# Edge-count windows built one ahead and placed singly, four PSUM banks for query and value, low parts on GpSimd, and one branch for the neighbour sums

**Profile.** How to read it: one execution, slowest core, us unless ns; L and a number is a source line. 1 busy time by engine, 2 the same in 40 slices (tenths; PEclk the granted TensorE clock), 3 DMA queues, 4 the chain that set the end, 5 groups by cost and what they waited for, 6 DMA issues and landing times.

```text
span 564.6 us, 9983 instructions
## 1 busy us (share of the span) xinstructions
PE 492.2 (87%) x3589; PEld 367.9 (65%) x3589; DVE 330.7 (59%) x755; ACT 250.6 (44%) x525; POOL 145.1 (26%) x132
## 2 busy tenths in 40 slices
PE   2879887998997999799699995997999978989792
PEld 2767555775664557466499994665999957866541
DVE  4778776352696984766264536643333376437776
ACT  4877423002733225434243564433335467733343
POOL 1550113000204801102232793001321223304312
PEclk9999999797998999999799999998999968999997
DMA  8501020200100100202200001000000295000014
GB/s 249 158 2 74 1 75 1 76 0 1 53 23 12 66 1 1 75 1 76 77 0 1 1 1 54 1 1 2 2 0 0 78 371 224 1 1 2 1 53 129
DMA packets 5247, 27.46 MB, mean 49 GB/s; under 512 B 1036, under 2 KB 1161, under 8 KB 3544
## 3 DMA queue, kind: packets, MB, share of 16 engines
q1 hardware_dynamic: 5208, 26.92, 13.6%
HBM read 24.36 MB, written 2.56 MB: 48 GB/s over the span
## 4 chain that ended last, share of the span: by engine, by line
PE 67%; DVE 17%; ACT 9%; issue 5%; DMA 1%; DVEq 0%; POOL 0%; SPq 0%; ACTq 0%
PE ps L458 41%; PE ps L617 16%; PE ps L443 5%; DVE stage L1528 2%; PE ps L512 1%; DVE r L1133 1%; PE ps L440 1%; PE ps L709 1%; DVE stat L1155 1%; ACT wslot L761 1%; DVE offsets L1118 1%; DVE late L1133 1%; DVE r L1598 1%; ACT late L869 1%; DVE late L1134 1%
## 5 line engine op out<-in xcount | busy, mean ns | idle before, releaser
L458 PE MATMUL ps<-r,wslot 128*128 128x250 f16 x840 | 101.2, 283 | 6.8 <-DVE r L1133 6.8
L458 PEld LDWEIGHTS ps<-r,wslot 128*128 128x128 f16 x840 | 85.1, 102 | 21.3 <-DVE r L1133 8.2
L617 PE MATMUL ps<-late,r 125*128 (+1 forms) x800 | 90.9, 276 | 8.2 <-issue 8.2
L617 PEld LDWEIGHTS ps<-late,r 125*128 125x128 f16 x800 | 79.3, 99 | 20.1 <-issue 9.2
L1657 POOL TENSOR_TENSOR wslot<-stage,wslot 128x2048 f16<-128x2048 f32 x8 | 33.6, 4202 | 195.6 <-ACT wslot L761 195.6
L458 PE MATMUL ps<-wslot,r 128*125 128x512 f16 x300 | 76.3, 407 | 4.0 <-DVE late L1134 4.0
L458 PEld LDWEIGHTS ps<-wslot,r 128*125 128x125 f16 (+1 forms) x300 | 41.7, 146 | 30.6 <-issue 8.0
L458 PE MATMUL ps<-wslot,late 128*125 128x512 f16 x240 | 56.1, 387 | 6.1 <-DVE late L1438 5.9
L772 ACT ACTIVATE late<-ps 125x500 f16<-125x500 f32 x25 | 14.7, 587 | 94.0 <-PE ps L443 94.0
L1678 POOL TENSOR_TENSOR late<-ohs,late 128x250 f16<-128x250 f32 x40 | 25.7, 652 | 105.2 <-ACT late L934 105.2
L458 PE MATMUL ps<-late,wslot 128*128 x480 | 51.5, 269 | 0.0
(11 more groups left out here) (181 smaller groups left out, 724.1 us busy)
## 6 DMA issues: line engine op xcount, KB each, us to landing
late<-in_tv SPq DMA_DIRECT2D x2, 4096.0 KB, 17.5
x<-in_x SPq DMA_DIRECT2D x5, 448.0 KB
out<-r SPq DMA_DIRECT2D x10, 224.0 KB
stage<-in_w_up SPq DMA_DIRECT2D x2, 1024.0 KB, 5.2
stage<-in_w_down SPq DMA_DIRECT2D x2, 1024.0 KB, 4.8
stage<-in_w_lin SPq DMA_DIRECT2D x1, 1024.0 KB, 6.0
stage<-in_w_k SPq DMA_DIRECT2D x1, 1024.0 KB, 4.7
stage<-in_w_q SPq DMA_DIRECT2D x1, 1024.0 KB, 4.8
```

What stands on the lines that cost most here:

```text
L458: last = nc.tensor.matmul(out, stat_(hs, b), mov(hm, b), start=start and n == 0, stop=stop and n == 3 * blocks - 1)
L617: last = nc.tensor.matmul(bank("t", m), u_nat[layer][:, p, h, m * 128:(m + 1) * 128], counts(h)[:, chunk], start=(start and h == 0 and p = ...
```

**Old kernel.**

| | before |
|---|---|
| median of 3 runs | 569.9 us (565.73 to 571.92) |
| profiled execution, its own time | 566.45 us |
| its span in the trace | 564.6 us |
| PE busy | 492.2 us (87%) |
| PEld busy | 367.9 us (65%) |
| DVE busy | 330.7 us (59%) |
| ACT busy | 250.6 us (44%) |
| POOL busy | 145.1 us (26%) |
| mean granted clock of TensorE | 0.946 |

**Task.**

```python
def gnn(x, src, dst):
    x = prelu(x @ lin_W.T + lin_b, lin_a)
    for l in range(2):
        agg = segment_sum(x[src], dst, num_segments=n)
        h = prelu((x + agg) @ conv_W1[l].T + conv_b1[l], conv_a[l])
        h = h @ conv_W2[l].T + conv_b2[l]
        x = relu(batch_norm(h) * bn_gamma[l] + bn_beta[l])
    return x

def mix(x):
    q, k, v = split(x @ w_qkv)             # 8 heads of 64
    q, k = softmax(q, over features) / 8, softmax(k, over nodes)
    out = (q @ (k.T @ (v / N))) @ w_out + b_out
    return layer_norm(out) * ln_scale

def ffn(x):
    g = (relu(x @ gfc1_w.T + gfc1_b) @ gfc2_w.T + gfc2_b).mean(over nodes)
    W1m, W2m = W1 + sum(g[e] * tv_W1[e]), W2 + sum(g[e] * tv_W2[e])   # b1, b2 alike
    return layer_norm(x + relu(x @ W1m.T + b1m) @ W2m.T + b2m) * lng + lnb

xn = layer_norm(x)
x = x + gnn(xn, src, dst) + mix(xn)
return x + ffn(layer_norm(x))
```

**Modification.** Windows, banks, low parts, branch and orders.

- A window is no longer tied to the chunk loops. The first up layer takes 4 windows, key 6 (after every third product), value 10 and mix 5. In the key stage VectorE builds a window three products ahead of TensorE's use of it; in the first up layer TensorE uses it two tiles after VectorE built it.
- Query and value products rotate over four PSUM banks (0 to 3, the new family "z") in place of two.
- The low parts of the linear layer's output (20 tiles of 128x250) are made by GpSimd and no longer by VectorE. GpSimd's low parts of a weight are made in four instructions of 512 columns in place of one of 2048.
- TensorE takes one branch on `is_rare`, which holds both graph layers whole; before it branched once for the second matrix and once in each layer. The addition of the identity to the counts is finished ahead of the test.
- In the expert stage ScalarE makes the high parts of the merged weights at other points between the hidden tiles, and GpSimd makes two low parts of hidden tiles ahead of its work on the second bias. The output goes in units of tiles (0,1), (2,3), (4,5), (6,7), (8), (9) in place of five pairs.

```diff
-WINDOWS = {"up0": 1, "k": 1, "v": 2, "mix": 1}
-UP_LAG, FIRSTS_AT = 5, 2
+WINDOWS = {"up0": 4, "k": 6, "v": 10, "mix": 5}
+UP_LAG, FIRSTS_AT, K_EVERY = 6, 2, 3
...
+    "z": [("qv", 2 * T, "dve", 0)],
+    "n": [("m", KB, "dve", 1), ("mix", T, "dve", 0), ("ffn2", T, "dve", 0)],
     "t": [("lin", 20, "act", 0), ("k", 20, "dve", 0), ("agg0", 20, "act", 0), ("down0", 20, "act", 0),
...
-RING = {"n": 2, "t": 4, "x": 2, "y": 2}
-
-BANKS_FROM = {"qv": ("t", "k", 17), "agg0": ("n", "mix", 9), "ffn2": ("t", "ffn1", 9)}
+RING = {"z": 4, "n": 2, "t": 4, "x": 2, "y": 2}
+
+BANKS_FROM = {"qv": ("t", "k", 17), "m": ("z", "qv", 17), "agg0": ("n", "mix", 9), "ffn2": ("t", "ffn1", 9)}
...
+UNITS = [(0, 1), (2, 3), (4, 5), (6, 7), (8,), (9,)]
...
-            if phase in BANKS_FROM and slot < 2:
-                family, last, uses = BANKS_FROM[phase]
-                wait_done(pe, family, last, uses + slot)
+            if phase in BANKS_FROM:
+                source, last, uses = BANKS_FROM[phase]
+                if slot < min(RING[family], RING[source]):
+                    wait_done(pe, source, last, uses + slot)
...
             for j in range(J):
                 for m in range(KB):
                     product("k", KB * j + m, m, weight("k"), m, xn_t, slice(j * CH, (j + 1) * CH))
-                    if KB * j + m:
-
-                        windows("k", *divmod(KB * j + m - 1, KB), KB)
-            windows("k", J - 1, KB - 1, KB)
+                    done = KB * j + m
+                    if done and done % K_EVERY == 0:
+                        window("k", done // K_EVERY - 1)
             wait_weight(pe, "q")
 
             for i, (kind, t) in enumerate(QV):
                 if (kind, t) == ("v", 0):
                     wait_weight(pe, "v")
-                natural_tile("qv", xn_t, weight(kind), t, i)
+                natural_tile("z", "qv", xn_t, weight(kind), t, i)
                 if kind == "q" and KN_LAG <= t < Q_FIRST:
                     pe.wait_ge(k_exp, KB)
                     for u in (2 * (t - KN_LAG), 2 * (t - KN_LAG) + 1):
                         flip_tile_to_nat("x", "kn", k_t, u)
                 if kind == "v" and t:
-                    windows("v", (t - 1) // 2, (t - 1) % 2, 2)
-            windows("v", HT - 1, 1, 2)
-
-            wait_done(pe, "n", "qv", 2 * T)
+                    window("v", t - 1)
+            window("v", T - 1)
+
+            wait_done(pe, "z", "qv", 2 * T)
             wait_done(pe, "x", "kn", T)
...
-                natural_tile("mix", q_t, mm, t)
-                if 1 <= t <= J:
-                    windows("mix", t - 1)
+                natural_tile("n", "mix", q_t, mm, t, t)
+                if 1 <= t <= WINDOWS["mix"]:
+                    window("mix", t - 1)
...
+            def layers(general):
+
+                for layer in range(L):
+                    if layer == 0:
+                        wait_done(pe, "x", "up0", T)
+                        pe.wait_ge(adj_ready if general else self_ready, 1)
+                    else:
+
+                        wait_weight(pe, "up1")
+                        for t in range(T + 2):
+                            if t < T:
+                                up_tile(1, t)
+                            if t >= 2:
+                                wait_done(pe, "x", "up1", t - 1)
+                                for m in range(KB if t < T + 1 else 0):
+                                    if t == 2:
+                                        wait_bank(pe, "t", "agg1", m, m)
+                                    add_tiles(1, m, [t - 2], lambda h: adj[:, h], slice(0, CH), start=True)
+                    gather(layer, general)
+                    wait_weight(pe, f"down{layer}")
+                    transposed(f"down{layer}", weight(f"down{layer}"), a_t,
+                               ready=lambda j: pe.wait_ge(tmp_free, KB + 20 * layer + KB * j + KB))
 
             pe.wait_ge(rare_ready, 1)
...
-                with pe.If(is_rare):
-                    gather(layer, True)
-                with pe.Else():
-                    gather(layer, False)
...
+                layers(True)
+            with pe.Else():
+                layers(False)
...
-            for j in range(J):
-                windows("k", j)
+            for i in range(WINDOWS["k"]):
+                window("k", i)
 
...
-                if i == J - 2:
+                if i == 1:
                     high_w1(1)
-                if i in (J - 1, J + 1):
+                if i in (J - 1, 2 * J - 2):
                     high_w2(int(i > J))
...
             reciprocal_of(3)
-            low_in(0, (0, 1))
-            low_in(0, (2, 3))
             low_pair(2)
             deviation_of(4)
             lin_chunk(1)
             reciprocal_of(4)
-            low_in(1, (0, 1))
-            low_in(1, (2, 3))
             low_pair(3)
             low_up0(0)
             lin_chunk(2)
             low_up0(1)
-            low_in(2, (0, 1))
-            low_in(2, (2, 3))
             low_pair(4)
             low_up0(2)
             lin_chunk(3)
             low_up0(3).then_inc(w_split, 1)
-            low_in(3, range(KB))
             lin_chunk(4)
-            low_in(4, range(KB))
 
             def low_up(layer, t):
                 low_tile_nat("x", f"up{layer}", u_nat[layer], 1 / S_W, t, t % 2)
...
-            for t in range(UP_LAG - 1, T):
+            for t in range(4, T):
                 low_up(0, t)
-                if t - UP_LAG + 1 < J:
-                    windows("up0", t - UP_LAG + 1)
+                if t - 4 < WINDOWS["up0"]:
+                    window("up0", t - 4)
...
-                    windows("k", j, m, KB)
+                    done = KB * j + m
+                    if done % K_EVERY == 0 and done // K_EVERY < WINDOWS["k"]:
+                        window("k", done // K_EVERY)
                     wait_full(dve, "t", "k", KB * j + m)
                     nc.vector.tensor_scalar(k_t[:, m, j * CH:(j + 1) * CH], bank("t", m), S_XW, None, ALU.mult, ALU.max,
...
-                wait_full(dve, "n", "qv", i)
-                q = heads_of(bank("n", i % 2)[0:P, :])
+                wait_full(dve, "z", "qv", i)
+                q = heads_of(bank("z", i % 4)[0:P, :])
                 then(nc.vector.tensor_reduce(qmax[:, t, :], q, AX.X, ALU.max))
-                nc.vector.tensor_tensor(heads_of(q_nat[:, t, :]), q, per_head(qmax[:, t, :]), ALU.subtract).then_inc(free["n", "dve"], 1)
+                nc.vector.tensor_tensor(heads_of(q_nat[:, t, :]), q, per_head(qmax[:, t, :]), ALU.subtract).then_inc(free["z", "dve"], 1)
...
-                    add_self(0, T - 1)
+                    add_self(0, T).then_inc(self_ready, 1)
...
             with dve.Else():
-                add_self(T - 1, T).then_inc(adj_ready, 1)
+                dve.sem_inc(adj_ready, 1)
 
             def prelu_pair(layer, j, m):
...
                 pool.wait_ge(w_high, i)
-                nc.gpsimd.tensor_tensor(wslot[:, i % SLOTS, 1].rearrange("p k n -> p (k n)"), stage[:, :],
-                                        wslot[:, i % SLOTS, 0].rearrange("p k n -> p (k n)"), ALU.subtract).then_inc(w_split, 1)
+                for k in range(KB):
+                    last = nc.gpsimd.tensor_tensor(wslot[:, i % SLOTS, 1, k, :], stage[:, k * D:(k + 1) * D],
+                                                   wslot[:, i % SLOTS, 0, k, :], ALU.subtract)
+                last.then_inc(w_split, 1)
 
             for g in range(POOL_NORM, HT):
                 normalize(g)
             nc.gpsimd.memset(ctx16[:, :, :, :], 0.0).then_inc(consts, 1)
+            for j in range(J):
+                for m in range(KB):
+                    chunk = slice(j * CH, (j + 1) * CH)
+                    pool.wait_ge(in_high, KB * j + m + 1)
+                    nc.gpsimd.tensor_tensor(in_t[:, 1, m, chunk], lin_t[:, m, chunk], in_t[:, 0, m, chunk], ALU.subtract
+                                            ).then_inc(in_low, 1)
             for name in ("k", "q", "v", "out"):
...
 
+            for i in range(2):
+                low_hidden(i)
             pool.wait_ge(b2_added, 1)
             nc.gpsimd.tensor_scalar(b2_row[0:2 * LOW_ROW, :], b2_row[0:2 * LOW_ROW, :], S_B, 1.0, ALU.mult, ALU.mult
...
             pool.wait_ge(b2_ready, 2)
-            for i in range(FB * J):
+            for i in range(2, FB * J):
                 low_hidden(i)
```

More of the change, by code:

```diff
@@ L126, in first_window @@
     at = 0
-    for name, per in WINDOWS.items():
+    for name, n in WINDOWS.items():
         if name == phase:
             return at
-        at += per * J
+        at += n
     raise KeyError(phase)
[L134 to L146, removed]
+assert sum(WINDOWS.values()) == NWIN and J == HT
+assert WINDOWS["up0"] == T - UP_LAG and WINDOWS["k"] == (KB * J - 1) // K_EVERY and WINDOWS["v"] == T and WINDOWS["mix"] < T - 3
+READER = {"lin": ("t", "lin"), "up0": ("x", "up0"), "k": ("t", "k"), "q": ("z", "qv"), "v": ("z", "qv"), "out": ("n", "m"),
```

(140 more changed lines are left out.)

58 lines of the change are left out of this document (18 added, 40 removed).

**After the run.** Change in run time: -6.3%.

| | before | after |
|---|---|---|
| median | 568.82 us (4 runs) | 532.79 us (4 runs, 531.56 to 535.64) |
| ratio | | 0.9374, 95% interval 0.9308 to 0.9439 |
| profiled execution, span | 564.6 us | 529.8 us |
| mean granted clock of TensorE | 0.946 | 0.96 |

A forecast was written before the change was run, and what follows sets the result against it. TensorE was taken to set the pace over most of the kernel; gains of 3 + 6 + 3 + 4.4 + 3, about 19 us, less 2 us, gave 553 us from 569.9, range 545 to 562 us.

The forecast's parts named there:

- The windows: TensorE's window starts wait seven times for offsets, 8.8 us; building one window ahead, placed singly, removes 6 us.
- The clock: Slower-side case: TensorE, packed more densely, gets its lower clock more often; with slower lows and a new fetch, 573 us.
- The linear lows on GpSimd: First linear and up stages: TensorE waits 6.8 us for VectorE's lows; moving twenty to GpSimd (13 us) gains 3 us.
- The four banks: Query and value: VectorE may lag two more tiles; 3 us of 5.0 us of eviction waits gained.
- One branch: Ahead of the neighbour sums: removes the later issue gap, 3.4 us, and about 1 us of the first.
- a fetch for the doubled body: Slower-side case: the jump over a duplicated branch body costs a new fetch; with slower lows and lower clock, 573 us.
- The expert stage and the output: Expert stage waits of 2.50 us (VectorE) and 3.43 us (TensorE): new orders give 2.5 us, splitting the last pair 0.5.
- The 2 us taken off for waits that come back behind VectorE: Deduction of 2 us from the summed gain of about 19 us, for waits that reappear behind VectorE.
- A rival reading: Follow-ups' theory B: long GpSimd lows holding up VectorE are the main cause; short lows alone would give 548 to 556 us.

**Why the prediction was half the size.**

The prediction named the right sources and the right way, and put the change at 17 us; it was 36 us (568.8 to 532.8). The main cause of the gain is that VectorE builds the windows of edge counts ahead of TensorE's use of them. The window part alone, laid into the kernel before, took it from 569.4 to 552.8 us; in the changed kernel, windows of the up and key stages built late again, with all else kept, took it to 546.6 us, 14 us back. The rest of the 36 us is spread over the other parts, as told below.

- **The windows: 6 us forecast, 16.6 us measured with the window part alone.** This is the step that failed. It took TensorE's waits for offsets (8.8 us over the kernel, seven waits) as the whole cost of a late window. In the up and key stages, which became 22.0 us shorter (18.0 us with the window part alone), TensorE's idle time fell from 10.7 to 0.3 us, and 11.8 us more came out of its busy time, which the prediction had taken as fixed. Of that, 6.2 us is in the windows' own matmuls: a group of 16 took 1.94 us where its offsets had just come and 1.09 us where they had long been there, at the same matmul shapes. Another 5.0 us is in the products, 4.4 us of it in the key stage, where the granted clock was 0.86 and is now 1.00. The load of the offsets before (duration in ns: least, median, most):

```profile
L436 PEldq TENSOR_LOAD <-offsets x25: 1102/1106/1297, 66.0 to 255.3; - x25
```

- **The clock: named only as a possible loss, it added to the gain.** The granted clock of this kernel moves between full speed and half of it, 2.4 and 1.2 GHz. Denser work was not granted less: the mean rose from 0.946 to 0.96. Behind waits the matmuls were often slow: 48 products took 6.70 us behind a wait of 4.26 us and 5.28 us at full clock; 320 matmuls of the second neighbour sum took 36.00 us behind a wait of 3.36 us and 34.34 us without a wait. The Trainium skill, TensorE: Matmul & The Clock Gate, section HAM oscillation, describes this pattern, a wait long enough for the clock to fall, so that the work behind it starts at the lower clock. The traces here agree in these two places, but not everywhere. In the kernel before with only GpSimd's instructions shortened, the same 320 matmuls took 34.34 us behind a wait of 3.24 us. In the linear layer 36 matmuls took 4.01 us in one trace and 6.70 us in another behind the same wait of 3.6 us, and 4.01 or 5.68 us behind a wait of 2.3 us. So the length of the wait ahead of them does not by itself foretell slow products, and what does stays open.
- **The linear lows on GpSimd: 3 us forecast, 0.6 us in these two traces.** TensorE's waits for VectorE there fell by 2.5 us (6.8 to 4.3), and TensorE began the fourth chunk of the linear layer 2.2 us earlier (38.06 to 35.82 us); the slow product just named (5.68 us in place of 4.01) gave 1.7 us back. Two other kernels with the linear stage of before began the up layer at 52.7 us, and four with that of the change between 48.3 and 49.3 us, so 3 us is nearer the usual gain than one pair of traces says. GpSimd took 15.0 us for the twenty tiles, near the 13 us forecast.
- **The four banks: 3 us forecast, 2.2 us found from the first query tile to the context, and not separable in the timed runs.** With two banks again the kernel took 533.7 us, the same within its uncertainty, though TensorE's 5.0 us of waits for VectorE's evictions were back in its trace (1.0 us of them lies behind the start of the context and is there with four banks too). In that stretch the traces of kernels with four banks took 79.4 to 82.1 us and those with two 81.5 to 84.1. How much of the 2.2 us the banks give stays open.
- **One branch: 4.4 us forecast.** TensorE's waits ahead of the neighbour sums fell from 8.2 to 3.8 us, as forecast, and in these two traces the slower matmuls behind the later one went with it: from the second up layer to the second down layer it took 75.9 us before and 71.0 after. No second gap of this kind, as of a fetch for the doubled body, was seen beyond the one of 3.8 us.
- **The expert stage and the output: 3 us forecast, 5.7 us found.** The 2.4 us up to the second expert layer are as forecast. The other 3.3 us are 1.6 us on TensorE's first tiles, which no longer start slowly behind a wait of 3.4 us (from their start to VectorE's last chain 8.85 us before, 7.26 after), and 1.7 us in the chain through the output units (21.7 to 20.0 us), three times the 0.5 us forecast. With the old orders of ScalarE and GpSimd put back the kernel took 537.7 us in place of 532.8.
- **The 2 us taken off for waits that come back behind VectorE** were not needed in the up and key stages, where TensorE's idle time went to nearly nothing. Behind these stages such waits did come back: among the query tiles TensorE waited 2.9 us for VectorE in place of 1.0, and in the value stage it waited twice for the offsets of a window, 2.2 us.
- **GpSimd's shorter instructions had no term in the sum.** With the long ones put back the changed kernel took 535.7 us in place of 532.8, and alone in the kernel before the short ones gave 568.1 us in place of 569.4: some 1 to 3 us, near the limit of what these runs can tell apart.

A rival reading was that GpSimd's long instruction, which held VectorE up, was the main cause. It does hold VectorE up: a 16-element operation of VectorE took 4.02 us in place of 0.15 and ended at 98.14 us with the GpSimd instruction beside it (98.12). The Trainium skill, SBUF — State Buffer, section Who interferes with whom, says that the two engines share a port pair, and that where VectorE runs in a mode that uses it, the one that issues first has it for its whole instruction while the other is blocked; the trace agrees in these ends, and does not show the mode. But by the two times just given it is a small part.

**What to carry to other kernels.**

A producer that is late by 0.4 us can cost three times that (0.39 us of wait and 0.85 us more in the 16 matmuls behind it): compare the duration of the same group of matmuls where its data came early and where it came late, and not only the waits ahead of it. When a change takes TensorE's waits away, look also for matmuls behind them that run slowly, and do not take their time as fixed; but several traces of the same stretch are needed, as the same wait was followed by fast matmuls in one and slow ones in another. In this kernel, 16 matmuls whose addresses are loaded at run time took 0.75 to 1.68 us where VectorE built their window two tiles or three products ahead, with work laid in front of them.

**What the runs showed of the hardware that was not expected.**

- Sixteen matmuls of 125x80 with addresses from registers took 1.84 to 2.10 us in the up and key stages of the kernel before where the offsets had just been written, and 1.09 to 1.17 us in the changed kernel's key stage; between value tiles most groups took 0.75 us.
- A 1x16 operation of VectorE took 4.02 us beside a GpSimd instruction of 2048 columns and 1.12 us beside one of 512 columns, 0.15 us alone.
- The branch with a value from memory left TensorE idle for 3.76 us in the changed kernel, and in the kernel before a branch on the value already loaded left it idle for 3.36 us, a time in which the profile shows nothing that it waited for:

```profile
389.76 2.54 PE L617 MATMUL ps<-late,r 125*128 125x250 f16 x16 [3.36 <-issue]
```

```profile
249.59 1.22 PE L612 MATMUL ps<-late,r 125*128 x5 [3.76 <-issue]
```

The first row is of the kernel before, at the second layer's branch, and the second of the changed kernel, at its only one.
